# Null-token rows of an attention kernel: both halves transposed at once into two PSUM banks, and copied ahead of the denominators

## The chip, the cores and the metric

The kernel runs on one core of a Trainium2 chip. Its time is the device time of one execution in microseconds (us). The engines are TensorE (PE; its weight loads are listed apart as PEld), VectorE (DVE), ScalarE (ACT), GpSimd (POOL) and SyncE (SP), which issues the transfers. Each engine works through its own list of instructions in order, and the lists meet only where an instruction waits for a semaphore. PSUM is the memory that TensorE writes; the kernel holds it as named banks of 128 partitions by 512 fp32 columns.

## The reference

Two layers with residuals. The first is causal attention of 16 heads with 64 columns each, over 4 batches of 1024 tokens of width 512, and the second a mixture of experts. The change touches the attention alone. Besides its 1024 tokens each batch has one null token, whose key and value come from the input `cond_64`:

```python
xn = ln(x, g_norm)
q = (xn @ Wq).reshape(b, n, HEADS, DIM_HEAD).transpose(0, 2, 1, 3)
...
k = jnp.concatenate([nk, k], axis=1)          # nk, nv: the null token
v = jnp.concatenate([nv, v], axis=1)
q = l2norm(q) * q_scale
k = l2norm(k) * k_scale
sim = jnp.einsum('bhid,bjd->bhij', q, k) * SCALE
attn_bias = jnp.concatenate([null_bias, bias], axis=-1)
sim = sim + attn_bias                         # then the causal mask
attn = jax.nn.softmax(sim, axis=-1)
out = jnp.einsum('bhij,bjd->bhid', attn, v)
```

The exponentials of the null token are one number for each query token and head. The kernel makes them with the tokens on the partitions, transposes them on TensorE, and adds their share of the outputs and of the softmax denominators with one matmul for each half of the tokens and head.

## The kernel before

**Windows.** For each of the 4 batches `windows` runs four windows, d = 0 to 3. A window is worth two pairs of heads, n0 and n0+1, and takes 10 iterations `it` of two fills each. A fill F is a piece of the causal score matrix of a pair of heads: TensorE makes its scores (L820), ScalarE takes the exponential (`exp`, L636), VectorE multiplies with the position bias (`weigh`, L1050), and TensorE multiplies with the values (`values`, L841). TensorE's scores run two fills ahead of its values: in iteration `it` it does scores(F), scores(F+1), values(F-2) and values(F-1). The first three fills of a pair make up its first half of 512 queries, the other seven its second half.

**Steps beside the fills.** All other work of a window is put between the fills by tables written out by hand, one for each engine: `PE_Q`, `ACT_Q`, `DVE_Q` for windows 0 to 2, and `PE_X`, `ACT_X`, `DVE_X` for window 3. A key (it, "pre" or "mid" or "end") is a place in an iteration. On TensorE "pre" lies behind the two scores, "mid" between the two values and "end" behind them. On ScalarE and VectorE "mid" lies between the two fills and "end" behind the second. The steps that matter here:

- NT(c) on TensorE (L890): four transposes of the null rows of token half c, into four partitions of a bank; eh(c) on ScalarE (L683, L684): two copies of them to the tile `eT`; el(c) on VectorE (L1110): the low part of the same rows.
- TQo(c) on TensorE (L878): four transposes of the normalised queries of pair n0+1, half c, into the bank psT; hi_o(c) on ScalarE (L672) and lo_o(c) on VectorE (L1091) take them out of psT. TQo(1) can write psT only when lo_o(0) has read it.
- Qa and Qb on TensorE (L858): the projection of the queries of the next window, in pieces. They write bank psQ in windows 0 to 2; window 3 has none and transposes x for the next batch instead.
- ev1 on VectorE (L1058) and den1 on ScalarE (L642, L643) take the outputs and denominators of the pair before out of psV; r0 on ScalarE (L648, L649) and rr on VectorE (L1063, L1064) make the reciprocal. values(F) of a new pair waits for ev1, den1, and its null rows in `eT` (L837 is the matmul that reads them).
- xs on VectorE (L1117), in window 3 of the first three batches: the row statistics of half of the next batch's x.

**Order.** All steps of the null rows count on one semaphore, `null_stage`, nine counts for each window. Both halves go through the one bank psT, so NT(1) waits for el(0), eh(1) for NT(1), el(1) for eh(1), and TQo(0), which writes psT as well, for el(1). NT(0) stands in iteration 0 "pre", NT(1) in iteration 0 "end", and TQo(0) in iteration 1 "pre", ahead of Qa. On ScalarE eh(1) stands behind den1 and r0.

Of the kernel before, what the change touches and what calls it, by code (L numbers as in the profile page):

```python
# [5 lines left out]
P = 128  # L6
# [4 lines left out]
ALU = mybir.AluOpType  # L11
ACT = mybir.ActivationFunctionType
# [5 lines left out]
NT = S // P  # L18
# [416 lines left out]
def fill_width(f):  # L435
# [1 line left out]
    return at + span(j, c)[1]  # L437


PE_Q = {(0, "pre"): (("NT", 0),), (0, "end"): (("NT", 1),), (1, "pre"): (("TQo", 0), ("Qa", 0)), (1, "mid"): (("TQo", 1),),  # L440
        (2, "mid"): (("Qb", 0),), (3, "end"): (("Qa", 1),), (4, "end"): (("Qb", 1),), (5, "end"): (("Qa", 2),),
        (6, "pre"): (("Qb", 2),), (7, "mid"): (("Qa", 3),), (8, "end"): (("TQe", 0), ("Qb", 3)), (9, "end"): (("TQe", 1),)}
ACT_Q = {(0, "mid"): (("eh", 0),), (0, "end"): (("den1", 0), ("r0", 0), ("eh", 1)), (1, "end"): (("hi_o", 0), ("hi_o", 1)),
         (2, "mid"): (("den0", 0),), (2, "end"): (("sq", 0), ("y", 0)), (4, "end"): (("sq", 1), ("y", 1)),
         (5, "end"): (("den1", 1), ("r0", 1)), (6, "end"): (("sq", 2), ("y", 2)), (7, "mid"): (("den0", 1),),
         (8, "end"): (("hi_e", 0), ("sq", 3), ("y", 3)), (9, "mid"): (("nexp", 0),), (9, "end"): (("hi_e", 1),)}
DVE_Q = {(0, "mid"): (("el", 0),), (0, "end"): (("ev1", 0), ("el", 1)), (1, "end"): (("rr", 0), ("lo_o", 0), ("lo_o", 1)),
         (2, "pre"): (("ev0", 0),), (2, "end"): (("red", 0),), (3, "pre"): (("qn", 0),), (3, "end"): (("norm", 0),),
         (4, "end"): (("red", 1),), (5, "pre"): (("qn", 1),), (5, "end"): (("ev1", 1),), (6, "end"): (("red", 2), ("rr", 1)),
         (7, "pre"): (("qn", 2), ("ev0", 1)), (8, "end"): (("lo_e", 0), ("red", 3), ("norm", 1)),  # L450
         (9, "pre"): (("qn", 3), ("pz", 0)), (9, "end"): (("pn", 0), ("lo_e", 1))}

PE_X = {(0, "pre"): (("NT", 0),), (0, "end"): (("NT", 1),), (1, "pre"): (("TQo", 0),), (1, "mid"): (("TQo", 1),),
        (2, "mid"): (("T", 0), ("T", 1)), (3, "end"): (("T", 2), ("T", 3)), (6, "pre"): (("T", 4), ("T", 5)),
        (7, "mid"): (("T", 6), ("T", 7)), (8, "end"): (("kv", 0), ("kv", 1)), (9, "end"): (("kv", 2),)}
ACT_X = {(0, "mid"): (("eh", 0),), (0, "end"): (("den1", 0), ("r0", 0), ("eh", 1)),
         (1, "end"): (("xy", 0), ("hi_o", 0), ("hi_o", 1)), (2, "mid"): (("den0", 0),),
         (2, "end"): (("xh", 0), ("xh", 1)), (3, "end"): (("xh", 2), ("xh", 3)), (4, "end"): (("xy", 1),),
         (5, "end"): (("den1", 1), ("r0", 1)), (6, "end"): (("xh", 4), ("xh", 5)), (7, "mid"): (("den0", 1),),
         (7, "end"): (("xh", 6), ("xh", 7))}  # L460
DVE_X = {(0, "mid"): (("el", 0),), (0, "end"): (("ev1", 0), ("el", 1), ("xs", 0)), (1, "pre"): (("xv", 0),),
# [21 lines left out]
def attention(nc, a, sb, dr, sem, psum):  # L483

    e = {n: sem(n) for n in EVENTS}
    cD, cA = sem("dve_chain"), sem("act_chain")
    psS, psV, psQ, psT = (psum["S0"], psum["S1"]), psum["V"], psum["Q"], psum["T"]
    ident, flipr, sel, eT, den_, rs0 = (sb[n] for n in ("ident", "flipr", "sel", "eT", "den", "rs0"))
# [20 lines left out]
    pz, pn = (small(32) for _ in range(2))  # L509
# [20 lines left out]

    def kv_bank(i):
        return psT if i == 1 else psQ

    def hl(ap):
        return ap.bitcast(F32)

    block_ctx = nc.Block()
    with block_ctx as block:  # L538
# [82 lines left out]
        def _(act):  # L621
# [55 lines left out]

            def eh(d, c):
                cols = slice(512 * c, 512 * (c + 1))
                act.wait_ge(e["null_stage"], 9 * d + 3 * c + 4)  # L680
                if d:
                    act.wait_ge(e["pv_made"], 2 * NF * d - NF + 4)
                act.activation(eT[0:4, cols], psT[0:4], ACT.Copy)  # L683
                act.activation(eT[64:68, cols], psT[0:4], ACT.Copy).then_inc(e["null_stage"], 1)  # L684

            def xy(b, i):
                w = slice(4 * i, 4 * i + 4)
# [46 lines left out]
            def windows(b, more):  # L734
                for d in range(4):
# [4 lines left out]
                    if d < 3:  # L740
                        table = ACT_Q
                        steps.update(sq=lambda k: sq(4 * D1 + 4 + k), y=lambda k: yy(4 * D1 + 4 + k),
                                     hi_e=lambda c: hi(n0 + 2, c), nexp=lambda i: nexp(D1 + 1))
                    else:
                        table = ACT_X
                        if more:
# [25 lines left out]
            for b in range(B):  # L772
                more = b + 1 < B
                X = 16 * (b + 1)
# [30 lines left out]
        def _(pe):  # L805
# [18 lines left out]
            def values(F):  # L824
                n, f = divmod(F, NF)
                pe.wait_ge(e["p_made"], F + 1)
                if f in (0, 3):
                    pe.wait_ge(e["ev_made"], 2 * n + (1 if f else 0))
                    pe.wait_ge(e["den_made"], 2 * n + (1 if f else 0))
                    if n % 2 == 0:  # L830
                        pe.wait_ge(e["null_stage"], 9 * (n // 2) + (9 if f else 6))
                if F % (8 * NF) == 0:
                    pe.wait_ge(e["v_stage"], 2 * (n // 8) + 2)
                for h in range(2):
                    if f in (0, 3):
                        c = f // 3
                        pe.matmul(psV[:, h], sel[:, n % 2 * 2 + h], eT[:, 512 * c:512 * (c + 1)], start=True, stop=False,  # L837
                                  skip_group_check=True)
                    for j, c, at in FILLS[f]:
                        q, w = span(j, c)  # L840
                        ins = pe.matmul(psV[:, h, q - 512 * c:q - 512 * c + w], V3[:, j, DH * (1 - h):DH * (3 - h)],  # L841
                                        E[:, F % 4, h, at:at + w], start=False, stop=(f + 1 in ENDS), skip_group_check=True)
                ins.then_inc(e["pv_made"], 1)

            def Q(X, i):

                b, tp = X // 16, X % 4
                buf, n = wst_of(X)
                t = 2 * tp + i
                if i == 0:  # L850
                    if X % 16 < 2:
                        pe.wait_ge(e["kv_copied"], 3 * b + 3)
                    else:
                        pe.wait_ge(e["qn_made"], X - 1 if X % 16 < 4 else X)
                    pe.wait_ge(e[f"wq_in{buf}"], 16 * n)
                for k in range(KD):
                    for s, (x, w) in enumerate(PROD):
                        ins = pe.matmul(q_bank(X)[:, 256 * i:256 * (i + 1)], xn_hl[x][:, k, t * P:(t + 1) * P], Wst[buf][:, w, k],  # L858
                                        start=(k + s == 0), stop=(k == KD - 1 and s == 2))
                if i:  # L860
                    ins.then_inc(e["q_made"], 1)

            def TQ(n, c):

                b, d = n // 8, n % 8 // 2
                pe.wait_ge(e["ql_made"], 2 * n + c)
                if n % 2:
                    pe.wait_ge(e["qn_made"], 16 * b + 4 * d + 4)
                    if c == 0:
                        pe.wait_ge(e["null_stage"], 9 * (4 * b + d) + 9)  # L870
                else:
                    pe.wait_ge(e["qn_made"], 16 * b + 4 * d + 2 * c + 2)
                    if n % 8 == 0:
                        pe.wait_ge(e["ev_made"], 2 * n)
                        pe.wait_ge(e["den_made"], 2 * n)
                        pe.wait_ge(e["kT_copied"], 4 * b + 2)
                for i in range(4):
                    ins = pe.transpose(tq_bank(n, c)[:, i * P:(i + 1) * P], qn[:, 4 * c + i, n % 2 * P:(n % 2 + 1) * P], ident[:])  # L878
                ins.then_inc(e["tq_made"], 1)

            def NT_(d, c):
                if c:
                    pe.wait_ge(e["null_stage"], 9 * d + 6)
                else:
                    pe.wait_ge(e["null_stage"], 9 * d + 3)
                    pe.wait_ge(e["ql_made"], 4 * d + 2)
                    pe.wait_ge(e["qn_made"], 4 * d + 4)
                for i in range(4):
                    t = 4 * c + i
                    ins = pe.transpose(psT[0:4, i * P:(i + 1) * P], pn[:, 4 * t:4 * t + 4], ident[:])  # L890
                ins.then_inc(e["null_stage"], 1)

            def T(b, o):
# [73 lines left out]
            def windows(b, more):  # L967
                for d in range(4):
                    n0, D1 = 8 * b + 2 * d, 4 * b + d
                    steps = dict(TQo=lambda c: TQ(n0 + 1, c), NT=lambda c: NT_(D1, c))  # L970
                    if d < 3:
                        table = PE_Q
                        steps.update(Qa=lambda k: Q(4 * D1 + 4 + k, 0), Qb=lambda k: Q(4 * D1 + 4 + k, 1),
                                     TQe=lambda c: TQ(n0 + 2, c))
                    else:
                        table = PE_X
                        if more:
# [30 lines left out]
            for b in range(B):  # L1008
                more = b + 1 < B
                X = 16 * (b + 1)  # L1010
# [29 lines left out]
        def _(dve):  # L1040
# [65 lines left out]

            def el(d, c):
                cols = slice(512 * c, 512 * (c + 1))
                dve.wait_ge(e["null_stage"], 9 * d + 3 * c + 5)
                dve.tensor_tensor(eT[32:36, cols], psT[0:4], hl(eT[0:4, cols]), ALU.subtract).then_inc(e["null_stage"], 1)  # L1110

            def xs(b, i):
                half = 1 - i
# [95 lines left out]
            def windows(b, more):  # L1209
                for d in range(4):  # L1210
# [6 lines left out]
                    if d < 3:  # L1217
                        table = DVE_Q
                        steps.update(red=lambda k: red(4 * D1 + 4 + k), qn=lambda k: qns(4 * D1 + 4 + k),
# [36 lines left out]
            for b in range(B):  # L1256
                more = b + 1 < B
                n, X = 8 * b + 7, 16 * (b + 1)
# [663 lines left out]
```

## Time and profile before

| | |
|---|---|
| median of 3 runs | 2459.38 us (2458.93 to 2460.22) |
| the profiled execution's own time | 2461.63 us |
| span in the profile, first to last instruction | 2459.9 us |
| mean granted TensorE clock | 0.935 of full speed |
| PE busy | 2179.0 us (89%) |
| DVE busy | 1359.3 us (55%) |
| ACT busy | 892.6 us (36%) |

A busy share is a mean over the whole span. The attention windows begin at 204 us, four for each batch, and the last of the 16 begins near 1557 us; between batches come the output projection and the layer norm, and from about 1693 us on the experts run, behind a barrier that all engines reach. A granted clock of 1.00 is 2.4 GHz and one of 0.50 is 1.2 GHz; a value between is a mean over a stretch that holds both. In the timeline rows, a row is one merged group of like instructions, with its start, its length, its count, and in brackets the idle time of the engine ahead of it and what ended it.

### The profile page before, as it was taken

To read this page: it belongs to the slowest core of one execution; us is meant where nothing else is said; L and a number is where in the kernel's file an instruction comes from. 1 tells how busy PE (TensorE), PEld (TensorE's weight loads), DVE (VectorE), ACT (ScalarE), POOL (GpSimd) and SP (SyncE) were. 2 spreads that over 40 slices of the span, in tenths; PEclk is the share of its full clock that TensorE was granted. 3 is DMA by queue.
4 is the path that set the end of the run, shared out by engine and by line. 5 is a ranking of instruction groups with operands and counts; after the bars stand their busy time and mean duration, and the time that the engine had idled before them with its cause. 6 is when DMAs were issued, how large, how long until landed. Compare 5 with 4: busy or idle time off the path is not lost. (4 is left out here: it accounts for less than half of the span.)

```text
span 2459.9 us, 30647 instructions
## 1 busy us (share of the span) xinstructions
PE 2179.0 (89%) x10478; PEld 1495.6 (61%) x10479; DVE 1359.3 (55%) x2633; ACT 892.6 (36%) x1418; POOL 173.5 (7%) x205
## 2 busy tenths in 40 slices
PE   3468998988999898999898999995899999999998
PEld 2256666676666576666577666564786444444686
DVE  4735667674676765666756666667333222222466
ACT  2214555433555432545532455532111222222211
POOL 0300000000000000000000000002441000000254
PEclk9758999998999898999898999997999999999999
DMA  5215111024111015101113211013784222222476
GB/s 124 70 52 163 35 52 53 17 82 133 52 52 40 29 49 166 52 18 52 52 35 108 89 52 35 18 43 121 243 285 146 94 90 89 94 85 94 150 234 197
DMA packets 139069, 224.13 MB, mean 91 GB/s; under 512 B 19136, under 2 KB 68928, under 8 KB 136912
## 3 DMA queue, kind: packets, MB, share of 16 engines
q1 hardware_dynamic: 122256, 185.65, 23.2%
q0 software_dynamic: 10240, 33.56, 4.3%
q10 hardware_dynamic: 6464, 3.46, 0.6%
q8 instruction: 69, 1.13, 0.2%
q14 instruction: 40, 0.33, 0.0%
HBM read 142.87 MB, written 79.77 MB: 91 GB/s over the span
## 5 line engine op out<-in xcount | busy, mean ns | idle before, releaser
L841 PE MATMUL psV<-E,V 128*128 128x512 f32 (+3 forms) x1536 | 571.7, 508 | 0.0
L1050 DVE TENSOR_TENSOR E<-E,EB 128x1024 f32<-128x1024 f32 (+3 forms) x384 | 351.3, 954 | 163.8 <-ACT E L636 162.3
L636 ACT ACTIVATE E<-psS,negc 128x1024 f32<-128x1024 f32 (+1 forms) x320 | 317.3, 1023 | 239.4 <-PE psS L820 237.8
L841 PEld LDWEIGHTS psV<-E,V 128*128 128x128 f32 x1536 | 272.9, 195 | 193.1 <-issue 145.4
L820 PE MATMUL psS<-QT,KT 64*128 64x512 f32 (+3 forms) x2304 | 261.4, 364 | 1.1 <-DVE LG L1207 1.1
L1683 PE MATMUL m_G<-m_wgu,m_late 128*128 x576 | 259.1, 592 | 0.0
L1807 DVE TENSOR_TENSOR m_lh<-m_G,m_lh 128x256 f32<-128x256 f32 (+1 forms) x104 | 52.7, 507 | 358.7 <-ACT m_lh L1602 358.7
L820 PEld LDWEIGHTS psS<-QT,KT 64*128 64x128 f32 x2304 | 190.4, 191 | 66.4 <-issue 35.9
L858 PE MATMUL psQ<-Wst,xnTh 128*128 128x256 f32 x896 | 197.9, 319 | 1.1 <-DVE kvs L1147 0.6
L1602 ACT ACTIVATE m_lh<-m_G 128x256 f32<-128x256 f32 (+1 forms) x104 | 46.7, 449 | 393.0 <-PE m_G L1683 216.5
L858 PEld LDWEIGHTS psQ<-Wst,xnTh 128*128 128x128 f32 x896 | 154.8, 207 | 23.9 <-issue 15.8
L1683 PEld LDWEIGHTS m_G<-m_wgu,m_late 128*128 128x128 f32 x576 | 103.8, 190 | 103.3 <-issue 103.3
L1712 PE MATMUL m_Y<-m_wd,m_late 128*128 x288 | 135.5, 593 | 0.0
L858 PE MATMUL psQ<-Wst,xnTl 128*128 128x256 f32 x448 | 132.4, 296 | 0.0
L946 PE MATMUL psS<-Woh,AOh 128*128 128x512 f32 x256 | 107.1, 418 | 19.4 <-DVE AOl L1181 19.4
L1058 DVE COPY AO<-psV 64x512 f32<-64x512 f32 x128 | 87.9, 687 | 59.3 <-PE psV L841 57.8
L1523 POOL MEMSET credit<- 128x1 f32 x9 | 0.4, 98 | 1583.0 <-POOLq L538 1583.0
L946 PE MATMUL psS<-Wol,AOh 128*128 128x512 f32 x256 | 103.7, 405 | 0.0
L946 PE MATMUL psS<-Woh,AOl 128*128 128x512 f32 x256 | 103.5, 404 | 0.0
L837 PE MATMUL psV<-eT,sel 128*128 128x512 f32 x128 | 86.8, 678 | 16.4 <-DVE AO L1058 7.7
L858 PEld LDWEIGHTS psQ<-Wst,xnTl 128*128 128x128 f32 x448 | 91.9, 205 | 0.0
L878 PE MATMUL psT<-ident,qn 128*128 128x128 f32 x224 | 39.8, 307 | 52.1 <-DVE eT L1110 44.7
(284 smaller groups left out, 3362.8 us busy)
## 6 DMA issues: line engine op xcount, KB each, us to landing
EB<-bias_rows SPq DMA_DIRECT2D x32, 1024.0 KB, 5.5
sorted_rows<-zero SPq DMA_DIRECT2D x4, 4608.0 KB, 22.8
m_xq<-sorted_rows SPq DMA_DIRECT2D x72, 256.0 KB, 2.7
expert_rows<-m_yo SPq DMA_DIRECT2D x72, 256.0 KB, 2.0
Wst<-wq_parts SPq DMA_DIRECT2D x16, 1024.0 KB, 8.5
xtok<-in_x SPq DMA_DIRECT2D x8, 1024.0 KB, 6.9
xt<-in_x SPq DMA_DIRECT2D x32, 256.0 KB, 2.8
x_rows<-y SPq DMA_DIRECT2D x32, 256.0 KB, 2.0
```

The costliest lines, as they stand in the source:

```text
L636: act.activation(E[:, F % 4, :, 0:w], psS[F % 2][:, :, 0:w], ACT.Exp, bias=sb["negc"][:]).then_inc(e["exp_made"], 1)
L820: ins = pe.matmul(psS[F % 2][:, h, at:at + w], KT[rows, ks, j * P:(j + 1) * P], QT[rows, n % 2, qs, q:q + w], start=(s == 0), stop=(s == 2))
L837: pe.matmul(psV[:, h], sel[:, n % 2 * 2 + h], eT[:, 512 * c:512 * (c + 1)], start=True, stop=False, skip_group_check=True)
L841: ins = pe.matmul(psV[:, h, q - 512 * c:q - 512 * c + w], V3[:, j, DH * (1 - h):DH * (3 - h)], E[:, F % 4, h, at:at + w], start=False, sto ...
L858: ins = pe.matmul(q_bank(X)[:, 256 * i:256 * (i + 1)], xn_hl[x][:, k, t * P:(t + 1) * P], Wst[buf][:, w, k], start=(k + s == 0), stop=(k = ...
L946: ins = pe.matmul(psS[t % 2][:, 0], (AOh, AOl)[x][:, t % 2, g], (sb["Woh"], sb["Wol"])[w][:, g], start=(g + s == 0), stop=(g == 7 and s == 2))
L1050: ins = dve.tensor_tensor(E[:, F % 4, :, at:at + w], E[:, F % 4, :, at:at + w], EB[n % 2][:, :, q - P * j:q - P * j + w], ALU.mult)
L1058: ins = dve.tensor_copy(AO[rows, n % 8, 512 * c:512 * (c + 1)], psV[rows, h])
L1602: act.activation(lh[:, r % 2, 0:n], psG[r % 2][:, 0:n], ACT.Copy, scale=0.01).then_inc(e["t_made"], 1)
L1683: ins = pe.matmul(psG[u][:], xT[:, u, k, :], wgu[:, bass.ds(x, 1), k, :].rearrange("p a n -> p (a n)"), start=(k == 0), stop=(k == KD - 1))
L1712: ins = pe.matmul(psY[:], hT[:, u, k, :], wd[:, bass.ds(x, 1), k, :].rearrange("p a n -> p (a n)"), start=(k == 0), stop=(k == kh - 1))
L1807: dve.tensor_tensor(lh[:, u, 0:n], psG[u][:, 0:n], lh[:, u, 0:n], ALU.max).then_inc(e["l_made"], 1)
```

## The change

NT(0) and NT(1) now stand together in iteration 0 "pre". NT(0) still writes psT, NT(1) writes psQ (`nt_bank`). eh(0) and eh(1) stand together behind the first fill of iteration 0, ahead of its second exponential, and so do el(0) and el(1). The counts of `null_stage` follow: eh waits for both transposes, el(1) for el(0) and eh(1), TQo(0) and the first values of the window for el(0) and eh(1), and Qa of the window's first projection, which writes psQ, for el(1).

```diff
-PE_Q = {(0, "pre"): (("NT", 0),), (0, "end"): (("NT", 1),), (1, "pre"): (("TQo", 0), ("Qa", 0)), (1, "mid"): (("TQo", 1),),
+PE_Q = {(0, "pre"): (("NT", 0), ("NT", 1)), (1, "pre"): (("TQo", 0), ("Qa", 0)), (1, "mid"): (("TQo", 1),),
...
-ACT_Q = {(0, "mid"): (("eh", 0),), (0, "end"): (("den1", 0), ("r0", 0), ("eh", 1)), (1, "end"): (("hi_o", 0), ("hi_o", 1)),
+ACT_Q = {(0, "mid"): (("eh", 0), ("eh", 1)), (0, "end"): (("den1", 0), ("r0", 0)), (1, "end"): (("hi_o", 0), ("hi_o", 1)),
...
-DVE_X = {(0, "mid"): (("el", 0),), (0, "end"): (("ev1", 0), ("el", 1), ("xs", 0)), (1, "pre"): (("xv", 0),),
+DVE_X = {(0, "mid"): (("el", 0), ("el", 1)), (0, "end"): (("ev1", 0), ("xs", 0)), (1, "pre"): (("xv", 0),),
...
+    def nt_bank(c):
+        return psQ if c else psT
...
-                act.wait_ge(e["null_stage"], 9 * d + 3 * c + 4)
+                act.wait_ge(e["null_stage"], 9 * d + 5)
...
-                act.activation(eT[0:4, cols], psT[0:4], ACT.Copy)
-                act.activation(eT[64:68, cols], psT[0:4], ACT.Copy).then_inc(e["null_stage"], 1)
+                act.activation(eT[0:4, cols], nt_bank(c)[0:4], ACT.Copy)
+                act.activation(eT[64:68, cols], nt_bank(c)[0:4], ACT.Copy).then_inc(e["null_stage"], 1)
...
-                        pe.wait_ge(e["null_stage"], 9 * (n // 2) + (9 if f else 6))
+                        pe.wait_ge(e["null_stage"], 9 * (n // 2) + (9 if f else 8))
...
+                    if X % 16 in (4, 8, 12):
+                        pe.wait_ge(e["null_stage"], 9 * (X // 4 - 1) + 9)
...
-                        pe.wait_ge(e["null_stage"], 9 * (4 * b + d) + 9)
+                        pe.wait_ge(e["null_stage"], 9 * (4 * b + d) + 8)
...
-                if c:
-                    pe.wait_ge(e["null_stage"], 9 * d + 6)
-                else:
+                if c == 0:
...
-                    ins = pe.transpose(psT[0:4, i * P:(i + 1) * P], pn[:, 4 * t:4 * t + 4], ident[:])
+                    ins = pe.transpose(nt_bank(c)[0:4, i * P:(i + 1) * P], pn[:, 4 * t:4 * t + 4], ident[:])
...
-                dve.wait_ge(e["null_stage"], 9 * d + 3 * c + 5)
-                dve.tensor_tensor(eT[32:36, cols], psT[0:4], hl(eT[0:4, cols]), ALU.subtract).then_inc(e["null_stage"], 1)
+                dve.wait_ge(e["null_stage"], 9 * d + 6 + 2 * c)
+                dve.tensor_tensor(eT[32:36, cols], nt_bank(c)[0:4], hl(eT[0:4, cols]), ALU.subtract).then_inc(e["null_stage"], 1)
```

TensorE's list of before at the start of a window with d = 1, from NT(0) (the first L890) to TQo(0) (L878); a row shows what is waited for in brackets:

```order
L890 MATMUL psT<-ident,small 4x128 [waits qn_made,ql_made,null_stage]
L890 MATMUL psT<-ident,small 4x128 x3
L841 MATMUL psV<-E,V_82 128x384 [waits p_made]
...
L890 MATMUL psT<-ident,small 4x128 [waits null_stage]
L890 MATMUL psT<-ident,small 4x128 x3
L820 MATMUL psS<-QT,KT 128x256 [waits exp_made]
L820 MATMUL psS<-QT,KT 128x256 x5
L820 MATMUL psS<-QT,KT 128x512 [waits ql_made,exp_made]
L820 MATMUL psS<-QT,KT 128x512 x5
L878 MATMUL psT<-ident,qn 128x128 [waits null_stage,qn_made,ql_made]
```

The same place in the changed kernel's list, whose lines are three to five higher (L893 is L890 of before, L883 is L878), to the first matmul of Qa (L863):

```order
L893 MATMUL psT<-ident,small 4x128 [waits qn_made,ql_made,null_stage]
L893 MATMUL psT<-ident,small 4x128 x3
L893 MATMUL psQ<-ident,small 4x128 x4
L844 MATMUL psV<-E,V_82 128x384 [waits p_made]
...
L823 MATMUL psS<-QT,KT 128x256 [waits exp_made]
L823 MATMUL psS<-QT,KT 128x256 x5
L823 MATMUL psS<-QT,KT 128x512 [waits ql_made,exp_made]
L823 MATMUL psS<-QT,KT 128x512 x5
L883 MATMUL psT<-ident,qn 128x128 [waits null_stage,qn_made,ql_made]
L883 MATMUL psT<-ident,qn 128x128 x3
L863 MATMUL psQ<-Wst_68,xnTh 128x256 [waits wq_in1,null_stage,qn_made]
```

NT(1) has moved ahead of the values of the pair before and waits for nothing of its own, and the first matmul of Qa has a wait more. ScalarE's list of before at the same window, from the first exponential of iteration 0 (L636) to hi_o (L672):

```order
L636 ACTIVATE E<-psS,negc 128x1024 [waits pv_made,s_made]
L683 ACTIVATE eT<-psT 4x512 [waits pv_made,null_stage]
L684 ACTIVATE eT<-psT 4x512
L636 ACTIVATE E<-psS,negc 128x1024 [waits pv_made,s_made]
L642 ACTIVATE den<-psV 64x512 [waits rr_made,pv_made]
...
L648 ACTIVATE rs_87<-den 128x1024 [waits nrm_made,den_made]
L649 ACTIVATE rs_87<-rs_87 128x1024 [waits act_chain]
L683 ACTIVATE eT<-psT 4x512 [waits pv_made,null_stage]
L684 ACTIVATE eT<-psT 4x512
L636 ACTIVATE E<-psS,negc 128x2x256 [waits pv_made,s_made]
L636 ACTIVATE E<-psS,negc 128x1024 [waits pv_made,s_made]
L672 ACTIVATE QT<-psT 128x512 [waits s_made,tq_made] x2
```

And in the changed kernel (L639 is the exponential, L686 and L687 are eh, L645 is den1, L651 and L652 are r0):

```order
L639 ACTIVATE E<-psS,negc 128x1024 [waits pv_made,s_made]
L686 ACTIVATE eT<-psT 4x512 [waits pv_made,null_stage]
L687 ACTIVATE eT<-psT 4x512
L686 ACTIVATE eT<-psQ 4x512 [waits pv_made,null_stage]
L687 ACTIVATE eT<-psQ 4x512
L639 ACTIVATE E<-psS,negc 128x1024 [waits pv_made,s_made]
L645 ACTIVATE den<-psV 64x512 [waits rr_made,pv_made]
...
L651 ACTIVATE rs_87<-den 128x1024 [waits nrm_made,den_made]
L652 ACTIVATE rs_87<-rs_87 128x1024 [waits act_chain]
L639 ACTIVATE E<-psS,negc 128x2x256 [waits pv_made,s_made]
L639 ACTIVATE E<-psS,negc 128x1024 [waits pv_made,s_made]
L675 ACTIVATE QT<-psT 128x512 [waits s_made,tq_made] x2
```

The same twelve kinds of instruction stand there, with eh(1) ahead of the second exponential instead of behind r0.

## Rows read from the trace of the kernel before

**Rows 1.** The page, part 1: busy us (share of the span), instructions.

```profile
PE 2179.0 (89%) x10478; PEld 1495.6 (61%) x10479; DVE 1359.3 (55%) x2633; ACT 892.6 (36%) x1418; POOL 173.5 (7%) x205
```

**Rows 2.** Waits of TensorE, whole span: us in total, times, longest.

```profile
PE psT L878 <- DVE eT L1110: 44.7, 15, 3.7
...
PE psT L890 <- DVE eT L1110: 7.9, 4, 2.0
...
PE psT L878 <- DVE QT L1091: 7.4, 3, 2.5
```

**Rows 3.** Timeline of TensorE, first batch, window d = 1.

```profile
275.77 0.60 PE L890 MATMUL psT<-ident,small 128*4 128x128 f32 x4
276.30 1.31 PE L820 MATMUL psS<-QT,KT 64*128 64x256 f32 x12
281.27 0.63 PE L878 MATMUL psT<-ident,qn 128*128 128x128 f32 x4 [3.66 <-DVE eT L1110]
...
286.94 0.60 PE L878 MATMUL psT<-ident,qn 128*128 128x128 f32 x4
```

**Rows 4.** Timeline of ScalarE, the same window.

```profile
273.37 0.59 ACT L683 ACTIVATE eT<-psT 4x512 fp32r<-4x512 f32 x1 [0.23 <-PE psT L890]
...
274.57 1.11 ACT L636 ACTIVATE E<-psS,negc 128x1024 f32<-128x1024 f32 x1
275.97 0.59 ACT L642 ACTIVATE den<-psV 64x512 f32<-64x512 f32 x1 [0.28 <-PE psV L841]
...
279.25 0.57 ACT L683 ACTIVATE eT<-psT 4x512 fp32r<-4x512 f32 x1
...
280.44 1.69 ACT L636 ACTIVATE E<-psS,negc 128x512 f32<-128x512 f32 x2
```

**Rows 5.** Timeline of VectorE, the same window.

```profile
282.16 1.23 DVE L1050 TENSOR_TENSOR E<-E,EB 128x1024 f32<-128x1024 f32 x1 [0.31 <-ACT E L636]
283.31 1.22 DVE L1063 SCALAR_TENSOR_TENSOR den<-den,rs 128x1024 f32<-128x1024 f32 x1
...
285.70 0.68 DVE L1091 TENSOR_TENSOR QT<-psT,QT 128x512 fp32r<-128x512 f32 x1
```

**Rows 6.** Stretches: us, PE busy (count), granted clock, DMA share, GB/s.

```profile
281.27:286.94 5.67, 5.67 (x23) 0.70 0.00 0
351.04:356.41 5.37, 5.37 (x23) 0.74 0.00 0
356.41:360.26 3.85, 3.85 (x26) 1.00 0.02 4
428.26:433.81 5.55, 5.55 (x25) 0.69 0.65 188
...
1568.07:1572.50 4.43, 4.43 (x9) 0.51 0.00 0
```

**Rows 7.** Timeline of VectorE, first batch, window d = 3.

```profile
416.16 1.38 DVE L1058 COPY AO<-psV 64x512 f32<-64x512 f32 x2
...
420.39 2.47 DVE L1117 BATCH_NORM_STATS2 small<-xtok 128x6 f32<-128x512 f32 x4
...
427.52 0.68 DVE L1091 TENSOR_TENSOR QT<-psT,QT 128x512 fp32r<-128x512 f32 x1
```

**Rows 8.** Timeline of TensorE, the same window.

```profile
428.26 0.66 PE L878 MATMUL psT<-ident,qn 128*128 128x128 f32 x4 [2.49 <-DVE QT L1091]
```

**Rows 9.** Timeline of ScalarE and TensorE, first batch, window d = 0.

```profile
209.02 1.11 ACT L636 ACTIVATE E<-psS,negc 128x1024 f32<-128x1024 f32 x1
...
209.77 0.60 PE L890 MATMUL psT<-ident,small 128*4 128x128 f32 x4 [1.99 <-DVE eT L1110]
...
210.30 2.14 PE L820 MATMUL psS<-QT,KT 64*128 64x256 f32 x12
```

**Rows 10.** Timeline of VectorE and TensorE, last batch, window d = 3.

```profile
1571.76 0.68 DVE L1091 TENSOR_TENSOR QT<-psT,QT 128x512 fp32r<-128x512 f32 x1
...
1572.50 0.66 PE L878 MATMUL psT<-ident,qn 128*128 128x128 f32 x4
```

More of the change, by code:

```diff
@@ L446 @@
          (8, "end"): (("hi_e", 0), ("sq", 3), ("y", 3)), (9, "mid"): (("nexp", 0),), (9, "end"): (("hi_e", 1),)}
-DVE_Q = {(0, "mid"): (("el", 0),), (0, "end"): (("ev1", 0), ("el", 1)), (1, "end"): (("rr", 0), ("lo_o", 0), ("lo_o", 1)),
+DVE_Q = {(0, "mid"): (("el", 0), ("el", 1)), (0, "end"): (("ev1", 0),), (1, "end"): (("rr", 0), ("lo_o", 0), ("lo_o", 1)),
          (2, "pre"): (("ev0", 0),), (2, "end"): (("red", 0),), (3, "pre"): (("qn", 0),), (3, "end"): (("norm", 0),),
@@ L451 @@
          (9, "pre"): (("qn", 3), ("pz", 0)), (9, "end"): (("pn", 0), ("lo_e", 1))}
-PE_X = {(0, "pre"): (("NT", 0),), (0, "end"): (("NT", 1),), (1, "pre"): (("TQo", 0),), (1, "mid"): (("TQo", 1),),
+PE_X = {(0, "pre"): (("NT", 0), ("NT", 1)), (1, "pre"): (("TQo", 0),), (1, "mid"): (("TQo", 1),),
         (2, "mid"): (("T", 0), ("T", 1)), (3, "end"): (("T", 2), ("T", 3)), (6, "pre"): (("T", 4), ("T", 5)),
         (7, "mid"): (("T", 6), ("T", 7)), (8, "end"): (("kv", 0), ("kv", 1)), (9, "end"): (("kv", 2),)}
-ACT_X = {(0, "mid"): (("eh", 0),), (0, "end"): (("den1", 0), ("r0", 0), ("eh", 1)),
+ACT_X = {(0, "mid"): (("eh", 0), ("eh", 1)), (0, "end"): (("den1", 0), ("r0", 0)),
          (1, "end"): (("xy", 0), ("hi_o", 0), ("hi_o", 1)), (2, "mid"): (("den0", 0),),
```

## The prediction

> **What bounds the kernel now.** I read the busy times first. TensorE works 89% of the span [rows 1], so a gain has to take time from TensorE: a wait of its own, or work at a low clock. The list of TensorE's waits comes next. It names the null rows twice: TQo(0) waits for el(1) 44.7 us in total, 15 times, and NT(1) waits for el(0) 7.9 us, four times [rows 2]. The four short ones are the windows d = 0, where no values lie between NT(0) and NT(1); the long ones are the 12 windows d = 1 to 3, at 3.66 us each [rows 3], and three more are trifles. Together that is 52.6 us, 2.1% of the time, and the change takes away the reason for all of it.
>
> So the question is what TensorE meets next. Its list after TQo(0) is Qa(0) (windows 1 and 2), the first values of the new pair, and then TQo(1). TQo(1) writes psT and can't start before lo_o(0) has read it. In window d = 1 lo_o(0) ends at 285.70 + 0.68 = 286.38 [rows 5], and TQo(1) starts at 286.94 [rows 3]. TensorE comes to TQo(1) only 0.56 us behind the moment at which it could start. Ahead of lo_o(0) VectorE does weigh and rr without a gap [rows 5], weigh waits for the second exponential of iteration 1, and ScalarE makes that one at the end of an almost closed row: from eh(0) at 273.37 to the pair of exponentials at 280.44 the list shows idle time of 0.28 us only [rows 4]. ScalarE is 36% busy as a mean and the bound of this stretch. The change alters the order on ScalarE there, not the amount of work.
>
> **The change in the windows d = 1 and 2 (eight of them).** eh(0) now waits for NT(1) too. Four transposes cost 0.53 us on TensorE, from 275.77 to the next work at 276.30 [rows 3], so eh(0) comes 0.53 us later. eh(1) is worth 280.44 - 279.25 = 1.19 us [rows 4] and moves ahead of the second exponential, which ends at 274.57 + 0.53 + 1.19 + 1.11 = 277.40, 1.72 us later. By then the values that den1 waited 0.28 us for are done, so that idle time goes. den1, r0 and the next exponentials follow directly: 280.44 + 0.53 - 0.28 = 280.69, which is 0.25 us later than before. weigh, rr and lo_o(0) shift by the same 0.25 us, and lo_o(0) ends at 286.63. From VectorE's end to TensorE's start it takes 0.06 us (428.20 to 428.26, [rows 7, 8]). So TQo(1) starts at 286.69 instead of 286.94: **0.25 us earlier, not 3.66**.
>
> Does TensorE get there in time? Its second scores of iteration 1 wait for the exponential that ends at 277.40. With 0.87 us for them (512 of the 768 columns of a stretch of 1.31 us, [rows 3]) TQo(0) starts at about 278.3. Qa's new wait, el(1), is done by then: eh(1) ends at 276.3 and el(1) is one VectorE instruction. The first values wait for ev1, which also moves by 1.72 us and ends near 280.0. Even at the speed that this stretch had before, 5.67 us [rows 6], TensorE reaches TQo(1) at 284. So TensorE now waits there, roughly 4 us in each of these windows: the stall has moved from ahead of TQo(0) to ahead of TQo(1). NT(1) as such costs TensorE nothing, since it only changes places.
>
> The moved stall also moves the clock's dip. After the 3.66 us wait TensorE runs at the lower level for a while: the mean granted clock is 0.70 over the 5.67 us behind it in window 1, 0.74 over 5.37 us in window 2, and 0.51 over 4.43 us in the last window [rows 6]. Against 1.00 that is 1.70, 1.40 and 2.17 us of lost work; The windows 1 and 2 of the other batches repeat the first two, and in none of the twelve does the clock keep 1.00. In windows 1 and 2 this loss cost nothing but the 0.56 us above, because lo_o(0) was late anyway. Behind TQo(1) nothing is late anyway. Window 3 shows that place: there TensorE waited 2.49 us ahead of TQo(1) [rows 8], and the transposes, values and scores that follow took 5.55 us at 0.69 against 3.85 us at 1.00 in window 2 [rows 6], 1.70 us more for the same 25 or 26 instructions. I take 1.40 us, the smallest of the four, because with a wait of 4 us a part of the slow stretch may pass while nothing runs; its bounds are 0 (it all passes in the wait) and 2.17. Sum for a window: 1.40 - 0.25 = +1.15, for eight **+9.2 us**.
>
> A rule of the Trainium skill speaks against this: the page "Perfetto Trace Analysis" (section Optimizing Tensor Performance, Matmuls) wants independent groups to rotate through different PSUM banks, so that the copy out of one lies beside the next group's matmuls. The trace has just that wait on one bank, 44.7 us of it; by the rule the two banks would take it all away, and the sum would be -52.6 us. It is weighed among the rivals.
>
> **Window d = 3 of the first three batches.** VectorE has xs behind el(1) here. ev1 ends at 416.16 + 1.38 = 417.54, but xs starts at 420.39 [rows 7], since el(1) between them waits for eh(1). Now ev1 is 1.72 us later and xs follows it at 419.26, 1.13 us earlier, and lo_o(0) with it. TQo(1) already waited for lo_o(0) here and had its slow clock behind it, so the clock stays as it is: 3 x -1.13 = **-3.4 us**. In the last batch window 3 has no xs. lo_o(0) ends at 1572.44 and TQo(1) starts at 1572.50 [rows 10], without slack. It gets the 0.25 us of ScalarE and the dip: +0.25 + 1.40 = **+1.65 us**.
>
> **Windows d = 0 (four).** NT(1)'s wait of 1.99 us goes [rows 9], and the first scores of iteration 1 run at once. The second scores need the second exponential, which ends at 209.02 + 0.53 + 1.19 + 1.11 = 211.85 now. They then take 0.87 us at full clock, or two thirds of the 2.14 us that both took at the low clock [rows 9], 1.43 us. TQo(0) starts at 212.8 to 213.3, where it started at 212.44. That is 0.33 to 0.88 us later, and TensorE is the bound behind it. I take 0.5, since what is done before the clock rises counts half: 4 x 0.5 = **+2.0 us**.
>
> **Sum:** 9.2 - 3.4 + 1.65 + 2.0 = +9.4 us. The attention ends at a barrier, so it all shows at the end. The profiled execution took 2461.63 us and lies 2.25 us over the median; on its scale this is 2471.0, on the median's **2468.8 us**, 0.38% slower.
>
> **The rivals.**
> - The wait moves, and the dip costs less, between 0.35 and 0.9 us for each of the nine moved stalls. The sum is 9p - 2.0 - 3.4 + 0.25 + 2.0, so 0 at p = 0.35 and +4.9 at p = 0.9. Time 2459.4 to 2464.3. For it: a longer wait can swallow a part of the slow stretch. Against it: none of the restarts in the trace lost less than 1.40.
> - The other side: the wait moves and the clock doesn't fall, or is back up when TQo(1) starts. With p = 0 and 0.33 in the windows d = 0 the sum is -2.0 - 3.4 + 0.25 + 1.3 = -3.8 us; if window 3 is spared its dip of 1.70 as well, -8.9. Time 2450.5 to 2455.6. The sign turns below p = 0.35; for 0.2% it needs window 3's part too. Against it stands that all stalls of 2 us and more at this place have a slow stretch behind them.
> - The two banks free TensorE and no other wait takes over: -52.6 us, 2406.8. That needs lo_o(0) 3.4 us earlier, and nothing in the change takes work from ScalarE or VectorE ahead of it.
>
> **How the numbers follow.** About 0.2% (4.9 us) is what a measurement of this kernel can tell from no change. The forecast with p over 0.9 has 0.64 and is slower by over 0.2%. The smaller dip has 0.23 and stays within. The kept clock has 0.11, of which 0.08 faster and 0.03 within; the freed TensorE has 0.02. So faster 0.10, same 0.26, slower 0.64. The upper end of the range is p = 2.17 with 0.88 in the windows d = 0, which gives +17.9, cut to 2476 because both at once is unlikely. The lower end is 2459, about no change: it leaves out the kept clock and the lowest part of the smaller dip.
>
> **What the profile of the changed kernel would show.** The wait of TQo's line for el is gone, and so is that of NT(1). In their place TQo's line waits for lo_o's, some 4 us in each of nine windows, and 5 in three, near 50 us in all. den1 shows no idle time ahead of it, and the exponentials behind r0 start about 0.25 us later against eh(0)'s old start. The granted clock is 1.00 from TQo(0) to the first values and falls about at TQo(1), with some 5.3 us from TQo(1) to the end of the next scores. If ScalarE shows idle time in that stretch, or TQo(0) still waits, the chain is wrong; if the chain is right and the clock stays up behind TQo(1), the price p was.

## The result and the profile after

The changed kernel takes 2488.03 us (median of 4 runs, 2487.83 to 2488.56) against 2459.75 us (2458.93 to 2460.22): a ratio of 1.0112, interval 1.01 to 1.0125. That is 28 us slower, where 9.4 us had been forecast. A second set of runs beside the experiments gave 2482.89 against 2456.79 us, 1.011 (1.0093 to 1.0127). The span of the profiled execution grew by 26.5 us; the head of the page and its part 1:

```profile
span 2486.4 us, 30647 instructions
...
PE 2189.9 (88%) x10478; PEld 1500.5 (60%) x10479; DVE 1360.3 (55%) x2633; ACT 892.2 (36%) x1418; POOL 174.4 (7%) x205
```

The number of instructions is the same, DVE and ACT are as busy as before, and PE is 10.9 us busier with the same matmuls. TensorE's waits in the changed kernel, which answer to [rows 2] (L883 is the line of TQo, L823 of the scores, L840 of the null rows' matmul):

```profile
PE psT L883 <- DVE QT L1094: 54.4, 12, 5.5
...
PE psS L823 <- ACT E L639: 17.8, 16, 3.1
...
PE psV L840 <- DVE AO L1061: 12.1, 13, 1.8
```

Both waits for the null rows (44.7 and 7.9 us) are gone. The last of the three lines, the wait of the first values for ev1, was 7.7 us before; the rest is new. TQo(1) waits for lo_o(0) in all 12 windows d = 1 to 3, 54.4 us. Another 17.8 us have appeared ahead of scores, for an exponential: 0.46 us in each window d > 0 and 3.06 or 3.07 us in each window d = 0. Window d = 1 of the first batch on TensorE, which answers to [rows 3]:

```profile
274.17 0.60 PE L893 MATMUL psT<-ident,small 128*4 128x128 f32 x4
274.61 0.60 PE L893 MATMUL psQ<-ident,small 128*4 128x128 f32 x4
...
278.83 0.96 PE L823 MATMUL psS<-QT,KT 64*128 64x512 f32 x6 [0.46 <-ACT E L639]
279.72 0.66 PE L883 MATMUL psT<-ident,qn 128*128 128x128 f32 x4
...
288.19 0.98 PE L883 MATMUL psT<-ident,qn 128*128 128x128 f32 x4 [4.20 <-DVE QT L1094]
```

TQo(0) no longer waits, and TQo(1) waits 4.20 us. ScalarE in the same window, which answers to [rows 4]:

```profile
275.25 0.59 ACT L686 ACTIVATE eT<-psT 4x512 fp32r<-4x512 f32 x1 [0.67 <-PE psQ L893]
...
276.45 0.59 ACT L686 ACTIVATE eT<-psQ 4x512 fp32r<-4x512 f32 x1
...
277.66 1.11 ACT L639 ACTIVATE E<-psS,negc 128x1024 f32<-128x1024 f32 x1
278.80 0.59 ACT L645 ACTIVATE den<-psV 64x512 f32<-64x512 f32 x1
...
282.08 1.68 ACT L639 ACTIVATE E<-psS,negc 128x512 f32<-128x512 f32 x2
```

den1 has lost its idle time, and from eh(0) to the last pair it is one closed row. The pair starts 282.08 - 274.17 = 7.91 us behind NT(0); before it was 280.44 - 272.73 = 7.71 us. That is 0.20 us later, where 0.25 had been worked out. The granted clock from TQo(1) to the end of the next scores, in window 1 of the first and of the last batch, which answers to [rows 6]:

```profile
288.19:293.77 5.58, 5.58 (x24) 0.69 0.01 3
...
1453.51:1460.30 6.79, 6.79 (x25) 0.59 0.01 2
```

Before, the same stretch of the first batch ran at full clock:

```profile
286.94:290.79 3.85, 3.85 (x25) 1.00 0.02 4
```

The dip (the stretch at the low clock) behind the moved wait costs 1.73 us in one batch and 2.94 us in the other. In the windows 1 and 2 of the first two batches the slow level (1.2 GHz) lasts about 3.4 us there, of the last two nearly 7 us. Lengths from one NT(0) to the next, read from the start of its row in the timelines and summed over the batches; window 3 holds the batch's end up to the next batch, and counts the three batches that have a next one:

| kernel | d = 0 (4) | d = 1 and 2 (8) | d = 3 to the next batch (3) |
|---|---|---|---|
| before | 263.20 | 557.01 | 531.40 |
| changed | 270.79 | 573.65 | 532.81 |
| changed, second set | 268.85 | 575.38 | 532.61 |

### The profile page after: what moved, and what is told of

It reads as the page before. It is cut to its first block and busy times, and to the rows that moved or that the text cites. A ratio compares the mean times of both kernels' runs of the same rounds, so it can differ in the third digit from the quotient of the medians.

```text
span 2486.4 us, 30647 instructions
## 1 busy us (share of the span) xinstructions
PE 2189.9 (88%) x10478; PEld 1500.5 (60%) x10479; DVE 1360.3 (55%) x2633; ACT 892.2 (36%) x1418; POOL 174.4 (7%) x205
## 3 DMA queue, kind: packets, MB, share of 16 engines
q8 instruction: 69, 1.13, 0.2%
## 5 line engine op out<-in xcount | busy, mean ns | idle before, releaser
L844 PE MATMUL psV<-E,V 128*128 128x512 f32 (+3 forms) x1536 | 575.1, 511 | 0.0
L639 ACT ACTIVATE E<-psS,negc 128x1024 f32<-128x1024 f32 (+1 forms) x320 | 317.2, 1023 | 257.3 <-PE psS L823 256.1
L844 PEld LDWEIGHTS psV<-E,V 128*128 128x128 f32 x1536 | 278.8, 200 | 196.2 <-issue 153.6
L823 PE MATMUL psS<-QT,KT 64*128 64x512 f32 (+3 forms) x2304 | 267.4, 367 | 18.8 <-ACT E L639 17.8
L823 PEld LDWEIGHTS psS<-QT,KT 64*128 64x128 f32 x2304 | 192.5, 192 | 89.7 <-issue 39.2
L863 PE MATMUL psQ<-Wst,xnTh 128*128 128x256 f32 x896 | 193.0, 314 | 1.2 <-DVE kvs L1150 0.6
L863 PEld LDWEIGHTS psQ<-Wst,xnTh 128*128 128x128 f32 x896 | 150.4, 201 | 24.0 <-issue 15.8
L863 PE MATMUL psQ<-Wst,xnTl 128*128 128x256 f32 x448 | 130.2, 291 | 0.0
L840 PE MATMUL psV<-eT,sel 128*128 128x512 f32 x128 | 81.6, 637 | 20.9 <-DVE AO L1061 12.1
L863 PEld LDWEIGHTS psQ<-Wst,xnTl 128*128 128x128 f32 x448 | 89.6, 200 | 0.0
L883 PE MATMUL psT<-ident,qn 128*128 128x128 f32 x224 | 41.1, 313 | 54.4 <-DVE QT L1094 54.4
```

Of the source, the lines that this page charges most:

```text
L639: act.activation(E[:, F % 4, :, 0:w], psS[F % 2][:, :, 0:w], ACT.Exp, bias=sb["negc"][:]).then_inc(e["exp_made"], 1)
L823: ins = pe.matmul(psS[F % 2][:, h, at:at + w], KT[rows, ks, j * P:(j + 1) * P], QT[rows, n % 2, qs, q:q + w], start=(s == 0), stop=(s == 2))
```

## The experiments

Each ratio is to runs of the kernel before on the same chip. These took 2457.76 us beside the two filled waits, the late TQo(1) in the changed kernel and the old windows 0, and 2456.79 us on another chip beside the other four. Ahead of window 0 the profiled executions differ by up to 9 us (NT(0) of the first window starts at 198.2 to 207.2 us) before anything that was changed runs, so the lengths of the windows tell more than the spans.

**The wait filled.** 32 matmuls whose results nobody reads, ahead of TQo(1) in the changed kernel:

```diff
+                if n % 2 and c == 1 and d:
+                    pe.wait_ge(e["null_stage"], 9 * (4 * b + d) + 9)
+                    for i in range(32):
+                        pe.matmul(psQ[:, 256:512], xn_hl[0][:, 0, 0:P], xn_hl[0][:, 0, 0:256], start=True, stop=True)
                 pe.wait_ge(e["ql_made"], 2 * n + c)
```

> The changed kernel with 32 extra matmuls of 256 columns ahead of TQo(1) in the windows d = 1 to 3, whose results nobody reads; at full clock they are worth about 3.5 us, less than the 4.2 to 5.5 us that TensorE waits there. Theory (the moved wait lets the clock fall behind it, and that loss is now on the path): the wait shrinks to about 0.7 us (2 us in window 3), TQo(1) starts when it did, and the transposes, values and scores behind it take about 3.9 us instead of 5.6 to 6.6. That is 1.7 to 2.8 us in each of 12 windows, some 20 to 24 us: 2464 to 2468 us. Rival (the time is lost to the later exponentials and outputs of the pair before; wait and clock are only their sign): 2486 to 2490 us, since the extra work takes nothing from ScalarE or VectorE.

Measured: 2455.55 us (2451.1 to 2458.73), ratio to the kernel before 0.9993 (0.9984 to 1.0003). All 28 us are gone. Window 1 of the first batch on TensorE (L887 is TQo, the second L844 is the values of iteration 2):

```profile
277.44 0.66 PE L887 MATMUL psT<-ident,qn 128*128 128x128 f32 x4 [0.37 <-DVE QT L1098]
277.93 1.90 PE L844 MATMUL psV<-E,V 128*128 128x384 f32 x8
279.76 1.65 PE L823 MATMUL psS<-QT,KT 64*128 64x512 f32 x12
281.35 1.13 PE L844 MATMUL psV<-E,V 128*128 128x256 f32 x4
```

TQo(1) starts 277.44 - 263.43 = 14.01 us behind NT(0), as in the changed kernel (14.02 us): the filling took nothing from the chain that holds it back. From there to the next values it takes 3.91 us instead of 5.58. In the eight windows 1 and 2 the clock reads 1.00 throughout, and their sum falls from 573.65 to 556.95 us. So the dip was worth 16.7 us there, and without it these windows are as long as before (557.01). The windows 3 fall from 532.81 to 527.13 us. The rival is out. The gain is larger than expected by window 3 and by the windows 0 (267.26 us), which the edit doesn't touch. The first batch's has no dip at all and takes 65.21 us. The other three, with the same wait of 3.07 us, take 67.34 to 67.36: they begin in the last 1.7 us of a slow stretch of the batch before and have one of 3.4 us of their own.

**The old wait filled.** 28 such matmuls ahead of TQo(0) in the kernel before:

```diff
+                if n % 2 and c == 0 and d:
+                    for i in range(28):
+                        pe.matmul(psQ[:, 256:512], xn_hl[0][:, 0, 0:P], xn_hl[0][:, 0, 0:256], start=True, stop=True)
                 pe.wait_ge(e["ql_made"], 2 * n + c)
```

> The kernel before with 28 such matmuls ahead of TQo(0) in the windows d = 1 to 3, where it waits 3.66 us. Theory (the dip behind that wait was hidden, because lo_o(0) holds TQo(1) back anyway): the clock stays at 1.00 behind the wait and some 1.4 to 2.2 us of lost work vanish in each window, yet TQo(1) can come only about 0.5 us earlier in windows 1 and 2 and not at all in window 3: -4 us, 2455 to 2456 us, with a new wait for lo_o(0) of about 1 us ahead of TQo(1). Rival (a dip costs its lost work wherever it lies): -17 to -20 us, 2440 to 2443 us.

Measured: 2458.05 us (2456.45 to 2459.03), ratio 1.0002 (0.9993 to 1.0012). The same window on TensorE (L868 are the extra matmuls, L881 is TQo):

```profile
272.80 3.61 PE L868 MATMUL psQ<-xnTh 128*128 128x256 f32 x28
276.54 0.63 PE L881 MATMUL psT<-ident,qn 128*128 128x128 f32 x4
...
281.71 0.66 PE L881 MATMUL psT<-ident,qn 128*128 128x128 f32 x4 [0.93 <-DVE QT L1094]
```

The clock stays at 1.00 behind TQo(0), and in its place TQo(1) waits 0.93 us for lo_o(0). The windows 1 and 2 become 2.4 us shorter in sum (554.63), where 4 us had been expected: TQo(1) comes 0.49 us earlier in window 1, but only 0.2 us in window 2. The windows 3 become 1.8 us longer (533.23), with TQo(1) waiting 4.95 us for lo_o(0) there instead of 2.49, and the total doesn't move. A dip behind TQo(0) was all but free, and the dip behind TQo(1) is not.

**TQo(1) later.** The changed kernel with TQo(1) behind the next values and scores:

```diff
-(1, "mid"): (("TQo", 1),),
+(2, "pre"): (("TQo", 1),),
```

in `PE_Q` and `PE_X`.

> The changed kernel with TQo(1) moved from iteration 1 mid to iteration 2 pre, behind values(F-1) and the next two scores, worth 1.9 + 1.7 us. Theory: TensorE does that work in the wait, reaches TQo(1) when lo_o(0) is done or nearly so, and the clock doesn't fall: about 4.2 us of wait and 1.7 us or more of lost work go in each of windows 1 and 2, somewhat less in window 3, some 55 to 65 us in all: 2423 to 2433 us, faster than both kernels. Rival (ScalarE's row in iterations 0 and 1 bounds the window whatever TensorE does there): the wait comes back a few instructions later, at the values or scores of iterations 2 and 3, and the time stays over 2475 us.

Measured: 2441.49 us (2436.4 to 2441.67), ratio 0.9935 (0.9919 to 0.9952). It is faster than both, by less than expected. The windows 1 and 2 sum to 534.54 us, 22.5 us under the kernel before, with the clock at 1.00. The windows 0, where TQo(1) waited for nothing, lose by it (273.46 us). In the windows 3 the slow level comes back, up to 10 us long, behind waits of 2.18 us for lo_o(0) and 1.79 us for the rows of x. TensorE's waits in this kernel:

```profile
PE psT L883 <- DVE QT L1094: 14.4, 12, 2.2
PE psV L840 <- ACT den L646: 12.2, 13, 2.2
```

The 54.4 us have become 14.4, and 12.2 us are new, for den0: hi_o(1) stands ahead of it in ScalarE's list and now waits for the later TQo(1).

**TQo(1) later in the kernel before.** The same edit without the change.

> The kernel before with only TQo(1) moved to iteration 2 pre. Theory: in windows 1 and 2 TQo(1) was no wait there, the 3.66 us ahead of TQo(0) and the dip behind it stay, so the move gives nothing there (0 to -0.5 us each); it takes the 2.5 us wait and some of the dip in three windows 3 and costs about 1 us in the windows 0: -12 to +2 us, 2446 to 2460 us. Rival (the late TQo(1) is good by itself, and the two banks have no part in the gain of that run): near 2441 us.

Measured: 2461.63 us (2455.62 to 2462.16), ratio 1.0015 (1.0005 to 1.0024). That is above the expected range. The gain of the run above does need the change, the two banks and the earlier copies together, and the rival is out. The expectation for the windows 1 and 2 was wrong: they grew by 9.2 us in sum (566.17). TensorE's idle time in them rose from 3.8 to 4.5 us each, by the wait for den0 that the later TQo(1) brings here too (12.2 us in all), and in the windows 2 the slow level lasts nearly 7 us instead of 3.4 (71.1 to 71.2 us a window). The windows 3 gained 8.7 us (522.72).

**Windows 0 as before.** The changed kernel with the old tables, bank and counts in the windows d = 0 (`d0_old`); the core of it, the same for ScalarE and VectorE:

```diff
-        return psQ if c else psT
+        return psQ if c and d % 4 else psT
...
+                        table = first(PE_Q, {(0, "pre"): (("NT", 0),), (0, "end"): (("NT", 1),)}, d)
```

> The changed kernel with the windows d = 0 as in the kernel before (one bank, NT(1) behind el(0), eh(1) behind the second exponential), the other windows as changed. The windows d = 0 became 2.1, 2.6, 1.5 and 1.4 us longer by the change. Theory (they lose to the second exponential, which is 1.7 us later and holds the second scores of iteration 1): all of it comes back, -7.6 us, 2480 to 2481 us. Rival (their loss is where the clock's slow stretches happen to fall, set by all that ran before): no more than 2 us come back, 2486 to 2488 us.

Measured: 2477.99 us (2475.82 to 2482.11), ratio 1.0085 (1.0068 to 1.0102). Of the 7.6 us that the windows 0 had lost 5.3 came back (265.48 us); the rest is a longer slow stretch in two of them (66.9 us, against 65.6 and 66.2). The other windows stayed as slow as in the changed kernel (573.31 us). In the changed kernel's second batch the place looks so on TensorE, which answers to [rows 9]:

```profile
599.71 1.65 PE L823 MATMUL psS<-QT,KT 64*128 64x512 f32 x6 [3.07 <-ACT E L639]
601.29 1.11 PE L883 MATMUL psT<-ident,qn 128*128 128x128 f32 x4
```

The wait of 1.99 us for el(0) has become one of 3.07 us for the second exponential, and the scores behind it run at the low clock.

**Only the transposes.** The changed kernel with eh(1) and el(1) back behind r0 and ev1; TQo(0) waits for el(0), Qa for el(1):

```diff
-ACT_Q = {(0, "mid"): (("eh", 0), ("eh", 1)), (0, "end"): (("den1", 0), ("r0", 0)), (1, "end"): (("hi_o", 0), ("hi_o", 1)),
+ACT_Q = {(0, "mid"): (("eh", 0),), (0, "end"): (("den1", 0), ("r0", 0), ("eh", 1)), (1, "end"): (("hi_o", 0), ("hi_o", 1)),
...
-                        pe.wait_ge(e["null_stage"], 9 * (4 * b + d) + 8)
+                        pe.wait_ge(e["null_stage"], 9 * (4 * b + d) + 7)
```

> The changed kernel with only one half of the change: both transposes together into two banks, but eh(1) and el(1) back at their old places behind r0 and ev1; TQo(0) waits for el(0) alone, and Qa, which writes psQ, for el(1). Theory (the harm comes from where TensorE's wait and the dip behind it lie): Qa now holds the wait that TQo(0) had, TensorE gets to TQo(1) about when lo_o(0) is done, and the dip lies ahead of TQo(1) again, where it is hidden: within 4 us of the kernel before in the windows 1 and 2, a little slower in window 3, 2454 to 2464 us in all. Rival (the early transposes into a second bank are what costs, by the later eh(0) and the new waits): 2478 us or more, near the changed kernel.

Measured: 2466.54 us (2465.61 to 2469.02), ratio 1.0041 (1.0026 to 1.0055). That is above the expected range, by the windows 3 (537.64 us, 6.2 over the kernel before); the windows 1 and 2 are 2.4 us over it (559.38), seven of the eight at 69.8 us. TensorE's waits (L863 is Qa):

```profile
PE psT L883 <- DVE QT L1094: 30.2, 4, 8.2
PE psQ L863 <- issue: 27.8, 8, 3.5
```

Qa now waits some 3.5 us in each window 1 and 2, in TQo(0)'s stead, with the dip hidden as before. The view names no releaser ("issue"); in window 1 of the first batch el(1) ends at 275.50 and Qa starts at 275.60. The windows 3 have no Qa, TensorE runs on to TQo(1) and waits up to 8.2 us there. Against the changed kernel on the same chip 16.4 of its 26.1 us are gone. So most of the loss comes with the copies ahead of den1 and r0, which let all of TensorE's work up to TQo(1) come early, and some with the transposes alone.

**The changed kernel again**, on the same chip.

> The changed kernel itself on this chip, beside the others: 2486 to 2490 us by its first runs. If the clock's slow stretches fall otherwise in these executions, its windows 1 and 2 are 71.2 to 72.3 us long by the number of slow stretches, as before, and the time moves with them by a few us.

Measured: 2482.89 us (2479.68 to 2485.84), below the expected range. The windows 1 and 2 are 71.2 to 72.3 us long, as in the first profile, with 3.4 or 7 us of slow level; only the first batch has the short one here, where it was two. The two profiled executions (2479.68 and 2488.11 us) are 8.4 us apart, and 7.7 us of that lie ahead of the first window (198.82 instead of 206.52 us).

**What gave something, together.** The changed kernel, windows 0 as before, TQo(1) late in windows 1 and 2, and the unread matmuls in window 3 alone:

```diff
+                        if d:
+                            table = {**table, (1, "mid"): (), (2, "pre"): (("TQo", 1),)}
...
+                if n % 2 and c == 1 and d == 3:
```

> The changed kernel with the windows d = 0 as before, TQo(1) at iteration 2 pre in the windows 1 and 2, and in window 3 the 32 unread matmuls ahead of TQo(1) where it was. Theory: each part is worth what it gave alone against the kernel before: windows 1 and 2 at 66.8 instead of 69.6 us (-22 us for eight), window 3 to the next batch 175.7 instead of 177.1 us (-5 us with the last batch), windows 0 unchanged within 2 us: 2428 to 2434 us. Rival (the windows 0 or the rest of the batch pay for it with slow stretches elsewhere): 2436 us or more.

Measured: 2420.70 us (2417.56 to 2423.08), ratio 0.9854 (0.9838 to 0.9871), 1.5% faster than the kernel before and below the expected range. The windows 1 and 2 sum to 534.59 us, the windows 0 to 263.34 us, both as expected, and the windows 3 to 520.27 us, 11.1 under the kernel before where 4 had been expected for three: the slow stretch near 47 us behind NT(0) is missing in two of them. Window 1 of its first batch (L890 is TQo, L843 the null rows' matmul):

```profile
277.86 0.65 PE L890 MATMUL psT<-ident,qn 128*128 128x128 f32 x4 [0.88 <-DVE QT L1105]
...
281.63 0.47 PE L843 MATMUL psV<-eT,sel 128*128 128x512 f32 x1 [0.83 <-ACT den L649]
```

Two waits of under 1 us are left of 4.20, and the clock stays up.

## Why the prediction was wrong

The direction and the mechanism held, and the size did not: forecast +9.4 us, measured +28 us, outside the range that ended at 2476. The sum of the four terms fell 17.3 us short of what they measured: 7.4 us in the windows 1 and 2, 5.6 in the windows 0, 4.8 in the windows 3 and -0.5 in the last window.

**The moved stall: right, but for its gain.** The waits for el went, the waits of TQo(1) for lo_o(0) came, with 54.4 us where near 50 had been said. ScalarE's row ends 0.20 us later (0.25 forecast). In window 1 TQo(1) stands 14.02 us behind NT(0) instead of 14.21, 0.19 us earlier (0.25 forecast). In window 2 it isn't earlier at all: 359.47 - 345.45 = 14.02 us behind NT(0) in the first batch, where it was 356.41 - 342.50 = 13.91. I had carried the 0.56 us by which TensorE was late in window 1 over to window 2, where it was 0.26 us. So the gain of 0.25 us in each of eight windows, 2.0 us in all, wasn't there: with the dip taken away by the filling these windows take 556.95 against 557.01 us.

A rule of the Trainium skill had spoken against this: the page "Perfetto Trace Analysis", section Optimizing Tensor Performance, Matmuls, wants independent groups to rotate through PSUM banks. The trace agrees that the wait on the bank goes, and differs on the time: TensorE only came sooner to the next wait.

**The price of the dip: the step that failed.** I took 1.40 us, the smallest of four prices, with the argument that a wait of 4 us lets part of the slow stretch pass. The eight windows 1 and 2 lost 16.7 us to it, 2.09 us each: 1.6 to 1.7 us in the four of the first two batches, and 2.3 to 2.7 us in the others, over my upper bound of 2.17. In the first two batches the clock fell only 0.2 to 0.9 us behind the start of TQo(1) and stayed low for 3.41 us, so nothing of the stretch passed in the wait. In the last two it fell 1.2 to 1.8 us ahead of TQo(1), but stayed low for 6.83 us, and 5.0 to 5.6 us of that lay on the work. So 2.17 was no upper bound, and the trace before could have told. Behind the same 3.66 us wait ahead of TQo(0) in window 3 of its first batch, TensorE's work up to the next wait ran wholly at the low clock, 5.05 us of which 2.5 were lost:

```profile
420.50:425.55 5.05, 5.04 (x10) 0.50 0.00 0
```

The row that gave 2.17 us [rows 6] leaves out the first 0.74 us of slow work: it starts at 1568.07, TQo(0) at 1567.33. The term of the windows 1 and 2 was +9.2 us and measured 16.6: 5.5 us more by the price and 1.9 by the missing gain. With 2.09 in place of 1.40 my sum would have been 15.7 us, 2475 us, still within the range. It left the range by the windows 0 and 3, where the clock was misjudged as well.

On this the Trainium skill, page "TensorE: Matmul & The Clock Gate", Part 1, section HAM oscillation, says that work which restarts after a long wait starts at the lower clock, and that it loses half of the throttled time. The trace agrees on the half: 0.69 as mean clock over 5.58 us is 1.73 us lost, and with the clock up the stretch was 1.67 us shorter. On the start it agrees in the last two batches alone; in the first two the clock fell a little later, as told above.

**Windows 0: too small.** Forecast +0.5 us each, measured +1.90 (7.6 us in all). The bounds of 0.33 and 0.88 us held the second scores alone. The wait for the exponential is 3.07 us, and the slow stretch covers Qa and the first values behind it as well, for about 7 us in the two windows that lost most. The one run of this window without a slow stretch took 65.21 us, against 67.35 with parts of two. NT(1) ran partly at the low clock there too, and eh(0) came 0.75 us later against NT(0) in the second batch and 1.08 in the last two, not 0.53. In the second set the windows 0 lost 5.65 us in all.

**Windows 3: right as far as the window goes, wrong in the total.** In the changed kernel xs (L1120) starts 423.99 - 416.73 = 7.26 us behind NT(0) instead of 420.39 - 411.96 = 8.43, 1.17 us earlier (1.13 forecast), and TQo(1) follows 1.05 us earlier:

```profile
423.99 2.47 DVE L1120 BATCH_NORM_STATS2 small<-xtok 128x6 f32<-128x512 f32 x4
```

But "the clock stays as it is" failed. To the next batch these windows are 0.30 to 0.76 us longer instead of 1.13 shorter. In the first batch the gain is gone behind the wait of 2.5 us near 47 us behind NT(0), where the low level lasts 6.83 us instead of 3.41. In the second batch it still stands at 1.4 us where TensorE waits 4.18 us for the first queries of the next batch, 139 us behind NT(0). Behind that wait the slow level then lasts 6.75 us instead of 3.5, though nothing was changed there. The sum was -3.4 us and measured +1.4.

**The last window** was +1.65 us and measured +1.11, up to the experts' first load. The four terms measured 16.6 + 7.6 + 1.4 + 1.1 = 26.7 us; with 0.66 us by which the first window began earlier in this profile that is 26.1 of the 26.5 us between the spans.

The rival with the smaller dip had the direction of my error backwards, and the kept clock and the freed TensorE did not occur. I had put the forecast's weight on the cheapest row of four; with the price of the nearest place, window 3's 1.70 us, the sum would have been 12 us, still too little.

What stays open is why the slow stretch behind the same wait lasts 3.4 us in two batches and 7 us in two, and why the places that were not edited changed with it. The experiments show the price of the dip by taking it away, not what sets its length.

## What to carry to other kernels

A stall that goes is worth only what lies between it and the next wait on the same engine, so look up when the next wait's other side is done before counting it. A stall of TensorE also has a place: if another late engine holds the next step anyway, the slow clock behind the stall is free, and if the stall moves behind that step, the same slow clock is paid in full. Once a wait has moved, move work into it: here two table entries turned a loss of 1.1% into a gain of 0.65%, and together with the old order in the windows 0 and the filled wait in the windows 3 into one of 1.5%. Take the price of a dip from every place that has one, not from the cheapest.

## What the runs showed of the hardware that had not been expected

- 32 matmuls that nobody reads, put into a wait of 4.2 to 5.5 us, made the changed kernel 27 to 32 us faster (2455.55 against 2482.89 and 2488.03 us, on different chips); in the windows 1 and 2 the clock read 1.00 throughout. The same kind of filling in the kernel before, which took away 1.4 to 1.7 us of lost work in each of eight windows, moved the total by nothing that can be measured (1.0002).
- Windows with the same instructions and the same wait differ by 2.1 us in one execution: windows 0 of the filled kernel took 65.21 us without a slow stretch and 67.35 us with parts of two.
- After the same wait of 4.20 us the low level lasted 3.41 us where it began behind the wait, and 6.83 us where it began 1.2 to 1.8 us before the wait's end.
- An edit moves slow stretches at places that it doesn't touch: behind the 4.18 us wait at the end of a batch the low level lasted 3.5 us in the kernel before and 6.75 us in the changed one.
